# Two transformer layers on one core: where the second layer's attention, the rope stage and the head transposes stand in the instruction order

## The chip, the cores and the metric

The kernel runs on one core of a Trainium2 chip. A core has five engines that run their own instruction queues in order and meet only at semaphores: PE (TensorE, matrix products, with PEld its weight loads), DVE (VectorE), ACT (ScalarE), POOL (GpSimd, here mostly the indirect DMAs) and SP (SyncE, here the plain DMAs). The metric is device microseconds (us) of one execution; less is better.

## The reference, cut to what matters

There are 16 sequences of 512 tokens and 128 features. Two layers follow each other.

```python
xn = _layernorm(x)
x = x + _L0_attn_ref(xn, ...) + _L0_ffn_ref(xn, ...)
xn = _layernorm(x)
x = x + _L1_attn_ref(xn, ...) + _L1_ffn_ref(xn, ...)

# _L0_attn_ref: 16 query heads of width 8, 4 key/value heads, rope, length norm of q and k
x = x + global_latent_attn(rmsnorm(x, norm1_w), ...)   # causal over 512 tokens
x = x + local_gqa_attn(rmsnorm(x, norm2_w), ...)       # causal, window of 32 tokens
# _L0_ffn_ref: 8 experts of width 512 with gelu, two per token, and one shared expert
# _L1_attn_ref: one head of width 128, rope, causal softmax over 512 tokens
# _L1_ffn_ref: 8 experts of width 256, two per token, with a limit on tokens per expert
```

## The kernel before, in words

The work of 16 sequences is a software pipeline. `for k in range(-1, seqs + 2)` runs `segment_a(k)` and then `segment_b(k)` on each engine; in one iteration sequence s = k, sequence m = k - 1 and sequence l = k - 2 are in different stages. Segment A loops over the 40 units of the global attention of s (a unit is one block of 128 keys by 128 queries for one key/value head and its four query heads), and segment B over the 24 units of the local attention of m. Everything else is hung on a unit's number i: constants such as `A_SECONDS` and `B_SCORES` say for PE and ACT at which i a piece stands, and `if i == ...` says it for DVE. So the order on each engine is written out by hand, and no scheduler changes it.

The pieces that matter here:

- `exps` (ACT, L648) turns a block of scores in PSUM into probabilities. PE writes scores two units ahead.
- PE's results go to a ring of four PSUM banks (`take`, `R = 4`). `ring_order` fixes in which order they are used, and PE may use a bank only once ACT has read what stood in it four uses before. ACT reads them in the same order.
- After the loop of segment A come the four blocks of the shared expert (`hidden_shared`, `gelu_shared`) and the first four of the 15 blocks of the routed experts (`hidden`, `gelu_tile`: the first expert batch). After the loop of segment B come the other eleven, 4 to 14 (the second batch). A block's second product (`second`, L1422) accumulates in `ybank`; `second_shared` (L1435, L1438) does that for the shared expert, and `y_copy` (DVE) empties it.
- ACT has one function table at a time: exponential in the loops, gelu in the expert batches. A change of table is a row ACT_TABLE_LOAD. There are four per iteration.
- The second layer's attention of sequence l runs in segment B in four steps qt = 0 to 3, each with (qt + 1) x 128 keys: `l1_scores` (PE), a copy (ACT), `peak` (DVE, the row maximum), the exponential (ACT, L799), `l1_recip` (DVE), `l1_turn_probs` (PE transposes) with a copy (ACT), `l1_pv` (PE) with a scaled copy (ACT, L808), and `finish` (DVE) at the end.
- The next sequence s + 1 enters in segment B: `layer_moments` and `layer_norm` (DVE), `turn` of xnT (PE), `project_g` (PE), four copies (ACT, L683 and L684), then on DVE `read_g`, `rope_turn`, `rope_lengths` (with three Newton steps for the root), `rope_stack` in two halves, `pick` twice (the two experts of a token) and `count_choices`. PE's `turn_heads` (four, L1520) transposes the stack, and ACT copies it to `QKT_g`. `rank_choices` (PE) in segment A uses the counts.
- `turn_tiles` (PE, L1390) transposes the gathered tokens for the experts; ACT copies each group twice (L669, L670), and DVE takes the difference (`tiles_low`, L1020).
- A block of attention output goes `turn_sums` (PE, L1493), `divide` (DVE), `turn_out` (PE, L1500), `oT_copy` (DVE, L1117). `turn_sums` waits for the `oT_copy` of the block before.

## Time and profile before

| | us |
|---|---|
| median of 3 runs | 2118.93 (2115.95 to 2130.02) |
| the profiled execution | 2114.7, of which span 2112.9 |
| busy in the span: PE, ACT, DVE, POOL | 1758.9, 1319.6, 1110.6, 535.2 |

A period of the pipeline is read between two table loads of ACT that open segment A. A timeline row is start, duration, engine, line, operation, and in brackets the idle time ahead of it with the engine it waited for. Records of PE overlap, so two starts are further apart or closer than a duration says. Times in the text are microseconds from the start of the span.

### The profile page before, as it was taken

The page shows a single profiled execution, that of the slowest core. Times are in us where ns is not written, and L with a number is a line of the kernel's source. Part 1 is how long each engine was busy: PE and PEld are TensorE (multiplying, and loading weights), DVE is VectorE, ACT ScalarE, POOL GpSimd, SP SyncE. Part 2 cuts the span into 40 slices and gives each one's busy share as a digit, 9 for nine tenths or more (in the row PEclk, how much of TensorE's full clock was granted, in tenths as well). Part 3 has the DMA queues.
Part 4 walks back from the last instruction along what each step waited for, and adds up shares of the span by engine and source line. Part 5 has one row for each costly group of instructions (what it writes and reads, how often), then busy time and mean ns, then how long its engine had stood idle before and what let it go on. Part 6 is the DMA issues. An engine that isn't in the chain of part 4 may idle for free.

```text
span 2112.9 us, 41263 instructions
## 1 busy us (share of the span) xinstructions
PE 1758.9 (83%) x13574; PEld 1132.0 (54%) x13574; DVE 1110.6 (53%) x4381; ACT 1319.6 (62%) x2521; POOL 535.2 (25%) x548
## 2 busy tenths in 40 slices
PE   0779898979889898988889898988989897989653
PEld 0265555646465555646465555646555564647342
DVE  3344556556455556546555565546555655635332
ACT  1647576767767676666767675766767676674420
POOL 0102213122040313123031323214031312330344
PEclk9989999999999999999999999999999999999767
DMA  5101010101011010101001010101101010100212
GB/s 163 34 11 43 22 48 26 49 16 46 19 28 42 26 49 26 45 16 41 28 22 48 26 48 16 55 10 29 41 27 48 26 49 11 45 25 26 84 25 21
DMA packets 119025, 77.18 MB, mean 37 GB/s; under 512 B 18001, under 2 KB 111642, under 8 KB 118810
## 3 DMA queue, kind: packets, MB, share of 16 engines
q1 hardware_dynamic: 103722, 55.58, 9.0%
q0 software_dynamic: 15104, 18.97, 3.4%
q8 instruction: 122, 2.00, 0.4%
q14 instruction: 77, 0.63, 0.1%
HBM read 40.89 MB, written 35.73 MB: 36 GB/s over the span
## 4 chain that ended last, share of the span: by engine, by line
PE 68%; ACT 10%; DVE 9%; issue 9%; POOL 1%; DMA 1%; SPq 1%; POOLq 0%; ACTq 0%; DVEq 0%
PE bank L1471 9%; PE bank L1422 9%; PE bank L1402 9%; PE bank L1455 6%; PE bank L1493 4%; ACT probs L648 4%; PE bank L1451 4%; PE bank L1572 3%; PE bank L1399 3%; PE bank L1585 2%; PE bank L1412 2%; PE bank L1435 2%; PE bank L1507 2%; ACT pr L799 2%; PE bank L1390 1%
## 5 line engine op out<-in xcount | busy, mean ns | idle before, releaser
L648 ACT ACTIVATE probs<-bank,lift 128x512 f32<-128x512 f32 (+2 forms) x1024 | 588.0, 635 | 249.6 <-PE bank L1455 247.7
L563 POOL TENSOR_TENSOR small<-small,consts 128x4 f32<-128x4 f32 x64 | 65.6, 1025 | 1122.0 <-DVE small L1089 652.3
L1422 PE MATMUL bank<-w,hid 128*128 x1920 | 269.5, 285 | 1.5 <-DVE yo L1065 1.5
L1422 PEld LDWEIGHTS bank<-w,hid 128*128 128x128 f32 x1920 | 242.3, 197 | 45.3 <-issue 45.2
L1402 PE MATMUL bank<-xsT_hi,w_parts 128*128 128x128 f16 x1920 | 220.5, 223 | 0.5
L674 ACT ACTIVATE hid<-bank 128x512 f32<-128x512 f32 x240 | 141.7, 597 | 107.8 <-PE bank L1402 107.6
L1402 PEld LDWEIGHTS bank<-xsT_hi,w_parts 128*128 x1920 | 173.3, 97 | 44.1 <-issue 4.1
L1402 PE MATMUL bank<-xsT_lo,w_parts 128*128 128x128 f16 x960 | 193.1, 220 | 0.0
L1471 PE MATMUL bank<-probs,V_g 128*32 128x512 f32 x1280 | 172.4, 611 | 12.5 <-ACT probs L648 12.5
L1451 PE MATMUL bank<-masks,ident 128*128 128x384 f16 (+2 forms) x640 | 171.3, 351 | 6.7 <-ACT probs L648 4.0
L1111 DVE RECIPROCAL rden<-bank 96x16 f32<-96x16 f32 (+2 forms) x160 | 40.2, 251 | 233.8 <-PE bank L1493 233.7
L1493 PE MATMUL bank<-consts,oparts 128*96 128x128 f32 (+2 forms) x640 | 103.6, 285 | 62.2 <-DVE oT L1117 39.1
L572 POOL DMA_INDIRECT xs_d<-xn,slotn x128 | 138.6, 1083 | 44.4 <-issue 44.4
L583 POOL DMA_INDIRECT yg<-y_d,slotn x128 | 134.0, 1047 | 37.8 <-issue 37.8
L592 POOL DMA_INDIRECT slot_d<-entry,slot x128 | 127.6, 997 | 37.0 <-issue 37.0
L1455 PE MATMUL bank<-QKT_g 32*128 32x512 f16 x640 | 124.9, 390 | 9.9 <-ACT probs L648 9.9
L1493 PEld LDWEIGHTS bank<-consts,oparts 128*96 128x96 f32 (+2 forms) x640 | 65.9, 131 | 90.7 <-DVE oT L1117 62.0
L1117 DVE COPY oT<-bank 128x96 f32<-128x96 f32 (+2 forms) x160 | 41.7, 261 | 126.1 <-PE bank L1500 97.2
L660 ACT ACTIVATE oparts<-bank 128x384 f32<-128x384 f32 (+2 forms) x160 | 83.0, 519 | 30.0 <-PE bank L1471 29.9
L1591 PE MATMUL bank<-consts,pr 128*128 128x128 f32 x160 | 31.3, 295 | 78.4 <-ACT pr L799 78.4
L1402 PEld LDWEIGHTS bank<-xsT_lo,w_parts 128*128 x960 | 94.9, 99 | 0.0
L1399 PE MATMUL bank<-delta,bias 128*128 128x512 f16 x240 | 92.6, 386 | 2.7 <-DVE xsT_lo L1020 2.7
(248 smaller groups left out, 3361.4 us busy)
## 6 DMA issues: line engine op xcount, KB each, us to landing
xs<-xs_d SPq DMA_DIRECT2D x16, 960.0 KB, 5.1
y_d<-yo SPq DMA_DIRECT2D x48, 256.0 KB
x<-x_dram SPq DMA_DIRECT2D x16, 256.0 KB, 2.8
xn_d<-xn SPq DMA_DIRECT2D x16, 256.0 KB, 2.6
out_dram<-out_sb SPq DMA_DIRECT2D x16, 256.0 KB, 2.7
y_d<-yo SPq DMA_DIRECT2D x16, 192.0 KB
hid<-in_L_ffn_w_dram SPq DMA_DIRECT2D x1, 2048.0 KB
xs_d<-xn,slotn POOLq DMA_INDIRECT x128
```

Source lines behind the costliest of these rows:

```text
L572: g_scattered.inc(nc.gpsimd.indirect_dma_start(xs_d, bass.IndirectOffsetOnAxis(ap=slotn[:, s % 2, k * T + t:k * T + t + 1], axis=0), xn[:, ...
L583: y_gathered.inc(nc.gpsimd.indirect_dma_start(yg[:, k, t, :], None, y_d, bass.IndirectOffsetOnAxis(ap=slotn[:, s % 2, k * T + t:k * T + t ...
L592: l_scattered.inc(nc.gpsimd.indirect_dma_start(slot_d, bass.IndirectOffsetOnAxis(ap=slot[:, k, t:t + 1], axis=0), entry[:, k, t, :], None, ...
L648: evac.inc(nc.scalar.activation(probs[:, unit % (3 * KVH), 0:n], b[:, 0:n], ACT.Exp, bias=lift[:, 0:1], scale=ATT_SCALE))
L674: evac.inc(nc.scalar.activation(hid[:, hid_slot(n), :], b[:, :], ACT.Gelu, scale=1.0 / W1_SCALE))
L1399: nc.tensor.matmul(b[:, :], bias[:, bass.ds(at[n], P)], delta[:, :], start=True, stop=False)
L1402: ins = nc.tensor.matmul(b[:, c * P:(c + 1) * P], w[:, bass.ds(at[n] * HC + c * P, P)], xh[:, g % 2, k * P:(k + 1) * P], start=False, stop ...
L1422: ins = nc.tensor.matmul(ybank[:, k * P:(k + 1) * P], hid[:, hid_slot(n), c * P:(c + 1) * P], w2[:, bass.ds(at[n] * HC + c * P, P)], start ...
L1451: nc.tensor.matmul(dst[d], ident16[:, :], masks16[:, m, at0:at0 + nq].unsqueeze(1).to_broadcast([P, J, nq]), start=True, stop=False)
L1455: filled.inc(nc.tensor.matmul(dst[d], QKT[rows, J, k_off:k_off + P], QKT[rows, 0:J, q0:q0 + nq], start=not mask, stop=True))
L1471: pv.inc(nc.tensor.matmul(obank[VROWS * g:VROWS * (g + 1), 0:J * nq], V[:, vblk, g, :], probs[:, (unit + g) % (3 * KVH), 0:J * nq], start= ...
L1493: ins = nc.tensor.transpose(misc[0:nq, j * P:(j + 1) * P], oparts[:, n % 2, j * nq:(j + 1) * nq], ident)
```

## The change

The order is changed on PE, ACT and DVE, and one instruction on POOL; what is computed stays the same. The four steps of the second layer's attention (`B_SCORES`, `B_TURN_PROBS`, `B_PV`) no longer stand at i = 0 to 12 but at 1 to 22, one step after the other. The shared expert's second products go to i = 0 to 5. The rope stage on DVE is cut: the turn in halves at i = 11 and 12, the lengths at 15, two Newton steps at 16 and one at 17, the first half of the stack at 19. The second half of the stack, `finish`, `pick` and `count_choices` stand after the loop, and the head transposes stand between blocks 5 and 6 and behind the tiles of group 3 in the second batch. `layer_moments` moves to the end of segment A with a buffer of its own (`mv_x`), and the root that follows it on POOL goes ahead of another one. In segment A two `second` open the loop, three others move from i = 23 to 27 to i = 32 to 38, `rank_choices` moves from 0 to 2, and the shared expert's first two blocks go ahead of the last values product.

```diff
-A_RANKS, A_TURN_Y2, A_PROJECT_L, A_TURN_L1, A_LOGITS, A_VALUES = 0, 1, 3, 10, 12, 14
+A_RANKS, A_TURN_Y2, A_PROJECT_L, A_TURN_L1, A_LOGITS, A_VALUES = 2, 1, 3, 10, 12, 14
-A_SECONDS = {2: 4, 4: 5, 6: 6, 8: 7, 13: 8, 15: 9, 17: 10, 19: 11, 23: 12, 25: 13, 27: 14}
-B_SCORES, B_TURN_PROBS, B_PV = (0, 2, 4, 6), (3, 5, 7, 9), (6, 8, 10, 12)
-B_TURN_X, B_PROJECT_G, B_HEADS, B_TILES = 8, 10, (19, 21), (20, 22)
-B_SHARED = [1, 2, 3, 4, 5, 6, 7, 8]
-B_SECONDS = {11: 0, 13: 1, 15: 2, 17: 3}
+A_SECONDS = {0: 4, 1: 5, 4: 6, 6: 7, 13: 8, 15: 9, 18: 10, 20: 11, 32: 12, 36: 13, 38: 14}
+B_SCORES, B_TURN_PROBS, B_PV = (1, 6, 11, 16), (5, 10, 15, 20), (8, 13, 18, 22)
+B_TURN_X, B_PROJECT_G, B_TILES = 7, 9, (20, 22)
+B_SHARED = [0, 0, 1, 1, 2, 3, 4, 5]
+B_SECONDS = {9: 0, 12: 1, 15: 2, 18: 3}
...
-BA_USES = [("hid", 0, 4, 2), ("hid", 0, 6, 2), ("tiles", 0, 3, 1), ("hid", 0, 8, NT - 8)]
+BA_USES = [("hid", 0, 4, 2), ("heads_g", 1, 0, 2), ("hid", 0, 6, 2), ("tiles", 0, 3, 1), ("heads_g", 1, 2, 2), ("hid", 0, 8, NT - 8)]
...
                     power(k - 2, l_pow_in, l_pow_out, 1, small1[:, 1, :], small1[:, 0, :])
                 if has(k):
                     scatter_tokens(k)
+                if has(k + 1):
+                    power(k + 1, ln_pow_in, ln_pow_out, 1, small[:, RSTD, :], small[:, VE, :])
                 if has(k):
                     power(k, pow_in, pow_out, 1, small[:, R2, :], small[:, MS2, :])
                 if has(k + 1):
-                    power(k + 1, ln_pow_in, ln_pow_out, 1, small[:, RSTD, :], small[:, VE, :])
                     power(k + 1, ln_pow_in, ln_pow_out, 2, small[:, R1, :], small[:, E1, :])
                 if has(k + 1):
                     pool.wait_ge(xnT_sb.sem, xnT_sb.at(k + 1, 1))
...
                         act.wait_ge(xn_lo.sem, xn_lo.at(s, 1))
                         tiles_copy(s, 0)
                 if has(s):
+                    gelu_shared(s, 0)
+                    gelu_shared(s, 1)
                     oparts_copy(global_block(s, T - 1), P, global_unit(s, ENDS[T - 1]))
-                    for c in range(HC):
-                        gelu_shared(s, c)
+                    gelu_shared(s, 2)
+                    gelu_shared(s, 3)
                     for n in GROUPS[0]:
                         gelu_tile(s, n)
...
-                    for n in range(4, 8):
-                        gelu_tile(s, n)
+                    gelu_tile(s, 4)
+                    gelu_tile(s, 5)
+                if has(s + 1):
+                    heads_copy("heads_g", s + 1, 0, QKT_g)
+                    heads_copy("heads_g", s + 1, 1, QKT_g)
+                if has(s):
+                    gelu_tile(s, 6)
+                    gelu_tile(s, 7)
+                if has(s + 1):
+                    heads_copy("heads_g", s + 1, 2, QKT_g)
+                    heads_copy("heads_g", s + 1, 3, QKT_g)
+                if has(s):
...
-                    if has(m) and i == 28:
-                        y_copy(m, 3)
+                    if has(s + 1) and i == 38:
+                        layer_moments(s + 1)
+                if has(m):
+                    y_copy(m, 3)
...
                         attended_g(s)
-                    if has(l) and i == 1:
+                    if has(l) and i == 2:
                         peak(l, 0)
-                    if has(s + 1) and i == 2:
-                        layer_moments(s + 1)
-                    if has(l) and i == 3:
-                        peak(l, 1)
-                    if has(s) and i == 3:
+                    if has(s) and i == 4:
                         second_norm(s)
-                    if has(l) and i == 4:
-                        l1_recip(l, 0)
-                        peak(l, 2)
                     if has(s + 1) and i == 5:
                         layer_norm(s + 1)
                     if has(l) and i == 6:
-                        l1_recip(l, 1)
-                        peak(l, 3)
+                        l1_recip(l, 0)
+                    if has(s) and i == 6:
+                        shared_add(s)
+                    if has(s + 1) and i == 7:
+                        layer_lengths(s + 1)
                     if has(l) and i == 8:
-                        l1_recip(l, 2)
-                    if has(s) and i == 9:
-                        shared_add(s)
-                    if has(l) and i == 10:
-                        l1_recip(l, 3)
+                        peak(l, 1)
                     if has(s + 1) and i == 11:
                         read_g(s + 1)
-                        rope_turn("g", copied_g, s + 1)
+                        rope_turn("g", copied_g, s + 1, [0])
+                    if has(l) and i == 11:
+                        l1_recip(l, 1)
                     if has(s + 1) and i == 12:
+                        rope_turn("g", copied_g, s + 1, [1])
+                    if has(l) and i == 13:
+                        peak(l, 2)
+                    if has(s + 1) and i == 13:
+                        rope_add()
+                    if has(s + 1) and i == 15:
                         rope_lengths("proj_g", s + 1, small[:, EPS1, :])
-                    if has(l) and i == 14:
-                        finish(l)
-                    if has(s + 1) and i == 14:
+                    if has(l) and i == 16:
+                        l1_recip(l, 2)
+                    if has(s + 1) and i == 16:
+                        rope_roots(2)
+                    if has(s + 1) and i == 17:
+                        rope_roots(1)
+                    if has(l) and i == 18:
+                        peak(l, 3)
+                    if has(s + 1) and i == 19:
                         if has(s - 1):
                             evacuated("heads_l", s - 1, T - 1)
                         rope_stack(0, stacked_g)
-                    if has(s + 1) and i == 15:
-                        rope_stack(1, stacked_g)
-                    if has(s + 1) and i == 17:
-                        pick(chained, 0, oh)
-                    if has(s + 1) and i == 18:
-                        pick(chained, 1, oh)
-                        gate_difference(s + 1)
-                    if has(s) and i == 19:
+                    if has(s) and i == 21:
                         y_copy(s, 0)
-                    if has(s + 1) and i == 20:
-                        count_choices(s + 1)
-                    if has(s) and i == 21:
                         tiles_low(s, 1)
-                    if has(s) and i == 23:
+                    if has(l) and i == 21:
+                        l1_recip(l, 3)
+                    if has(s) and i == 22:
                         tiles_low(s, 2)
                 if has(m):
                     oT_copy(local_block(m, BLOCKS_L - 2, seqs), *LOCAL[-2][0:2])
+                if has(s + 1):
+                    rope_stack(1, stacked_g)
+                if has(m):
                     divide(local_block(m, BLOCKS_L - 1, seqs), LOCAL[-1][1])
                     oT_copy(local_block(m, BLOCKS_L - 1, seqs), *LOCAL[-1][0:2])
                 if has(s):
                     tiles_low(s, 3)
+                if has(l):
+                    finish(l)
+                if has(s + 1):
+                    pick(chained, 0, oh)
+                    pick(chained, 1, oh)
+                    gate_difference(s + 1)
+                    count_choices(s + 1)
             for k in range(-1, seqs + 2):
                 segment_a(k)
...
                 if has(s):
                     n = global_block(s, T - 1)
-                    values_g(s, UNITS_G - KVH)
                     load_ids(s)
                     hidden_shared(s, 0)
                     hidden_shared(s, 1)
-                    turn_sums(n, P)
+                    values_g(s, UNITS_G - KVH)
                     hidden_shared(s, 2)
                     hidden_shared(s, 3)
+                    turn_sums(n, P)
+                    hidden(s, 0)
                     turn_out(n, (T - 1) * P, P)
-                    hidden(s, 0)
                     hidden(s, 1)
                     attn_g.inc(project_out(T - 1, wo_g, n + 1))
                     hidden(s, 2)
...
+                if has(s + 1):
+                    turn_heads("heads_g", s + 1, 0, stacked_g)
+                    turn_heads("heads_g", s + 1, 1, stacked_g)
...
+                if has(s + 1):
+                    turn_heads("heads_g", s + 1, 2, stacked_g)
+                    turn_heads("heads_g", s + 1, 3, stacked_g)
+                if has(s):
```

What this does to the order is shown at three places of a middle iteration. The first is ACT at the end of segment B's loop; `xsT_hi` and `turned` are the copies of a tile group, `QKT_g` those of the heads, and `pr<-pr` is the exponential of step qt = 3. Before:

```order
L648 ACTIVATE probs<-bank,lift 128x128 x2
L688 ACTIVATE QKT_g<-bank 128x5x128 x2
L648 ACTIVATE probs<-bank,lift 128x128 x2
L669 ACTIVATE xsT_hi<-bank 128x512
L670 ACTIVATE turned<-bank 128x512
L660 ACTIVATE oparts<-bank 128x384
L688 ACTIVATE QKT_g<-bank 128x5x128 x2
L669 ACTIVATE xsT_hi<-bank 128x512
L670 ACTIVATE turned<-bank 128x512
L660 ACTIVATE oparts<-bank 128x128
L674 ACT_TABLE_LOAD
```

The same place after the change:

```order
L649 ACTIVATE probs<-bank,lift 128x128 x2
L670 ACTIVATE xsT_hi<-bank 128x512
L671 ACTIVATE turned<-bank 128x512
L798 ACTIVATE pr,psums<-pr,top 128x512
L665 ACTIVATE prT<-bank 128x512
L661 ACTIVATE oparts<-bank 128x384
L670 ACTIVATE xsT_hi<-bank 128x512
L671 ACTIVATE turned<-bank 128x512
L807 ACTIVATE out_sb<-bank,psums 128x128
L661 ACTIVATE oparts<-bank 128x128
L675 ACT_TABLE_LOAD
```

The head copies are gone from here, and the last step of the softmax stands between the two tile groups. The second place is DVE in the rope stage; `rt` and `rq` are the Newton steps, `oT` is `oT_copy`, `rden` and `otok` are `divide`. Before:

```order
L984 SCALAR_TENSOR_TENSOR rt<-rq 128x80
L985 TENSOR_TENSOR rt<-rt,msum 128x80
L986 SCALAR_TENSOR_TENSOR rq<-rt,rq 128x80
L1117 COPY oT<-bank 128x96
L1194 TENSOR_TENSOR out_sb<-out_sb,xl 128x512
L992 TENSOR_TENSOR qn<-t,rq 128x320
L993 CAST stack<-qn 128x40x8
L994 TENSOR_TENSOR stack<-qn,stack 128x40x8
```

After, from the first half's turn on:

```order
L972 TENSOR_TENSOR t<-qkv,consts 128x320
L977 TENSOR_TENSOR t<-qkv,consts 128x160 x2
L1132 COPY oT<-bank 128x96
L1198 TENSOR_TENSOR pr<-pr,consts 128x128
L1199 TENSOR_REDUCE top<-pr 128x1
L1200 TENSOR_SCALAR top<-top 128x1
L983 TENSOR_TENSOR t<-t 128x640
L1126 RECIPROCAL rden<-bank 96x16
L1127 TENSOR_TENSOR otok<-bank,rden 96x4x4x8
L987 TENSOR_REDUCE msum<-qn 128x80
```

An `oT_copy`, a `peak` and a `divide` now stand inside the stage, where before the whole of it came ahead of `oT_copy`. The third place is PE at the start of segment A; `masks,ident` and `QKT_g` are the scores of four units, `before` and `chosen` those of `rank_choices`, and `consts,x` is the transpose of y2. Before:

```order
L1451 MATMUL bank<-masks,ident 128x512 x2
L1455 MATMUL bank<-QKT_g 128x512 x2
L1546 MATMUL bank<-before,consts 128x40
L1547 MATMUL bank<-chosen,consts 128x32
L1513 MATMUL bank<-consts,x 128x128 x4
L1455 MATMUL bank<-QKT_g 128x512 x2
```

After (the pair ISA and MATMUL is repeated eight times, two blocks of `second`):

```order
L1478 MATMUL bank<-masks,ident 128x512 x2
L1482 MATMUL bank<-QKT_g 128x512 x2
L1449 ISA
L1449 MATMUL bank<-w,hid 128x128
L1449 ISA
L1449 MATMUL bank<-w,hid 128x128
```

Two blocks of `second`, which need no bank of the ring, now stand between the first four score blocks and the next use of the ring.

## Rows read from the trace of the kernel before

**Rows 1.** Page, parts 1 and 4: busy time by engine, and the last-ending chain.
```profile
PE 1758.9 (83%) x13574; PEld 1132.0 (54%) x13574; DVE 1110.6 (53%) x4381; ACT 1319.6 (62%) x2521; POOL 535.2 (25%) x548
...
PE 68%; ACT 10%; DVE 9%; issue 9%; POOL 1%; DMA 1%; SPq 1%; POOLq 0%; ACTq 0%; DVEq 0%
```

**Rows 2.** ACT timeline: start us, duration us, line; table loads that open segment A.
```profile
260.48 1.28 ACT L648 ACT_TABLE_LOAD   x1
...
857.46 1.28 ACT L648 ACT_TABLE_LOAD   x1
...
981.11 1.28 ACT L648 ACT_TABLE_LOAD   x1
...
1820.73 1.28 ACT L648 ACT_TABLE_LOAD   x1
```

**Rows 3.** Windows of a period: stretch, length, busy us (PE, PEld, DVE, ACT, POOL), PEclk, DMA.
```profile
980.30:1026.00 45.70, 43.95 (x315) 25.97 (x313) 26.93 (x108) 34.56 (x63) 9.88 (x10) 1.00 0.19 56
1026.00:1031.70 5.70, 3.65 (x26) 0.94 (x25) 1.37 (x5) 4.25 (x8) 0.00 (x0) 1.00 0.00 0
...
1039.30:1086.10 46.80, 37.10 (x274) 24.36 (x272) 29.20 (x123) 28.68 (x64) 20.78 (x22) 0.96 0.10 29
```

**Rows 4.** PE timeline, segment B: waits in brackets, records before and after one.
```profile
1062.76 0.63 PE L1591 MATMUL bank<-consts,pr 128*128 128x128 f32 x4 [2.16 <-ACT pr L799]
...
1067.98 0.85 PE L1471 MATMUL bank<-probs,V_l 128*32 128x384 f32 x8
...
1069.83 1.06 PE L1422 MATMUL bank<-w,hid 128*128 x8
...
1074.08 0.64 PE L1493 MATMUL bank<-consts,oparts 128*96 128x128 f32 x4 [2.60 <-DVE oT L1117]
...
1077.27 1.28 PE L1471 MATMUL bank<-probs,V_l 128*32 128x384 f32 x8
...
1080.38 0.72 PE L1520 MATMUL bank<-ident,stack 128*128 128x128 f16 x10
```

**Rows 5.** DVE timeline, segment B: first and last of the rope stage.
```profile
1066.64 0.29 DVE L1006 TENSOR_TENSOR V_g<-qkv,small 128x128 f32<-128x128 f32 x1 [1.48 <-ACT qkv L683]
...
1073.49 0.24 DVE L986 SCALAR_TENSOR_TENSOR rq<-rt,rq 128x80 f32<-128x80 f32 x1
1073.77 0.26 DVE L1117 COPY oT<-bank 128x96 f32<-128x96 f32 x1
```

**Rows 6.** Windows around two PE waits, columns as in Rows 3.
```profile
1061.00:1066.00 5.00, 3.24 (x23) 2.77 (x24) 0.70 (x3) 3.93 (x10) 3.81 (x5) 1.00 0.06 16
...
1074.00:1077.00 3.00, 2.92 (x16) 2.18 (x16) 2.86 (x12) 0.00 (x0) 2.39 (x3) 0.63 0.09 21
```

**Rows 7.** PE timeline, start of segment A in two iterations.
```profile
983.14 0.42 PE L1546 MATMUL bank<-before,consts 128*128 128x40 f32 x2 [1.07 <-ACT probs L648]
...
985.20 1.16 PE L1422 MATMUL bank<-w,hid 128*128 x8
...
861.77 2.08 PE L1422 MATMUL bank<-w,hid 128*128 x8
```

**Rows 8.** ACT timeline, segment B: copies and exponentials of the second layer.
```profile
1061.78 0.74 ACT L799 ACTIVATE pr<-pr,top 128x512 f32<-128x512 f32 x1
1062.39 0.22 ACT L799 ACTIVATION_READ_ACCUMULATOR pr<-pr,top 128x1 f32 x1
1063.42 0.60 ACT L664 ACTIVATE prT<-bank 128x512 f32<-128x512 f32 x1 [0.81 <-PE bank L1591]
1064.01 1.05 ACT L648 ACTIVATE probs<-bank,lift 128x384 f32<-128x384 f32 x2
1065.32 0.50 ACT L683 ACTIVATE qkv<-bank 128x400 f32<-128x400 f32 x1 [0.26 <-PE bank L1528]
1065.72 0.43 ACT L684 ACTIVATE qn<-bank 128x320 f32<-128x320 f32 x1
...
1082.98 0.60 ACT L669 ACTIVATE xsT_hi<-bank 128x512 f16<-128x512 f32 x1 [0.31 <-PE bank L1390]
```

46 lines of the change are left out of this document (22 added, 24 removed).

## The prediction

> **What bounds the kernel now.** I read the page first. PE is busy for 83% of the span and is 68% of the chain that ended last, ACT and DVE are 10% and 9% of it [rows 1]. So it is PE's time, with waits in it that other engines make. The loads of ACT's table that open segment A give the period: from 260.48 to 1820.73 there are 13 of them, (1820.73 - 260.48) / 13 = 120.0 us each [rows 2]. One of them is longer, from 857.46 to 981.11, 123.65 us.
>
> The windows of one period show where PE waits [rows 3]. In the 45.70 us of segment A's loop up to the tiles it is busy for 43.95 and waits for 1.75; in the next 5.70 us, up to the shared expert, it waits for 2.05; in the 46.80 us of segment B's loop it is busy for 37.10 and waits for 9.7. The two expert batches have hardly a wait. So what a change of order can give is 13.5 us a period at the very most, and segment B has most of it.
>
> Within segment B the timeline of PE shows two kinds of wait [rows 4]. At 1062.76 it waited 2.16 us for the exponential of the second layer's softmax (L799); there are four such steps in the first half of the loop, and each goes PE, ACT, DVE, ACT, PE. At 1074.08 it waited 2.60 us for an oT copy. DVE shows why [rows 5]: the rope stage runs without a break from 1066.64, its last Newton step starts at 1073.49, and the oT copy that PE needs stands behind it, at 1073.77. ACT is busy for 28.68 of the 46.80 us and DVE for 29.20 [rows 3], so neither is full.
>
> The long wait has a second price. After 2.16 us the granted clock was still 1.00 (2.4 GHz), after 2.60 us the next 3 us had 0.63, most of it at 1.2 GHz [rows 6]. Eight records of the local values product took 1.28 us there and 0.85 us before [rows 4]. A mean of 0.63 over 3 us is 2.2 us at the low level, and it went on a little beyond; I take 3.5 us in all, in which the work took 1.28 / 0.85 = 1.5 times as long: 1.2 us lost, an estimate.
>
> **The change part by part.** The numbers of one kind of instruction stay, so PE's work stays, and the sum is one of waits.
>
> *Segment B.* PE's busy 37.10 us lose the 1.2 us of the slow clock, if it does not fall, and the four head transposes, 0.72 us for a pair of blocks [rows 4], 1.4 in all less the overlap of records, say 1.1. That leaves 34.8 us. Then I followed the new order on the three engines, each instruction behind what releases it, with the durations of these rows, and found six waits of PE:
> 1. Transposed probabilities of step 1. ACT makes four copies of the projections (0.50 and 0.43 a pair), two probabilities (1.05) and then the exponential [rows 8]. Two of the copies lie under PE's second half. What remains behind the last projection is 0.9 + 1.05 + 0.6 = 2.6 us, and PE has about 1.1 us of scores and sums to do: 1.5.
> 2. Step 2: the exponential is behind one pair of probabilities, and a block of `second` (1.06 [rows 4]) covers most: 0.5.
> 3. Sums of block 3 behind the copy of the last scores: 0.6.
> 4. Step 3: its exponential stands behind both copies of tile group 1. Two copies at 0.60 with overlap are 1.1, and the exponential takes 0.74 and 0.22 more [rows 8]: 2.05.
> 5. Sums of block 4 behind the copy of prT (0.60 [rows 8]) and one of oparts: 1.0.
> 6. `turn_out` of block 4: DVE's `divide` for it is behind `tiles_low` of group 2, and that is behind ACT's two copies, 1.1 + 0.7 + 0.55, less two products of PE: 1.2.
>
> Together 6.85, where the loop had 9.7. The shared expert's products, moved to the start, cover the load of the exponential's table, so no wait stands there. The loop then takes 34.8 + 6.9 = 41.7 us against 46.8: 5.1 saved.
>
> *The second batch* gets the head transposes, 1.1 us of PE, and ACT their copies, which lie under the blocks of `hidden`. Net of segment B: 4.0 us saved. DVE has `finish`, `pick` and `count_choices` behind the last `tiles_low`, 4 us; only `rank_choices` waits for them, and by my count DVE is through about 3 us ahead of segment A. If that cover were gone it would cost what is late.
>
> *Segment A, start.* PE waits 1.07 us for probabilities and ACT's table at 983.14, and 0.5 us a little later [rows 7]. Two blocks of `second` (1.16 us for the one at 985.20) fill that; behind them about 0.5 us remain, since the projection now waits for the copy of y2T. Saved: 1.1. `rank_choices` is 2 us later, and so the scatter and the load of the tokens; these are turned some 20 us behind their landing, so nothing waits.
>
> *Segment A, end.* Three `second` are taken out of the stretch with the rotations, where ACT then is the slower one, about 1.0 us of new wait; they cover the waits ahead of the shared expert, 2.05 us less 1.1 for loading the expert numbers, which stay. Saved: nothing to speak of, 0.0 to 0.4, I take 0.2.
>
> *`layer_moments`, POOL.* Two microseconds of DVE go where DVE idles, and the root is ready before segment B. They free DVE around step 0. Bound: nothing to 0.5 us; I take nothing.
>
> Sum of a full period: 4.0 + 1.1 + 0.2 = 5.3. My six waits have no margin for the handing over between engines, 0.04 to 0.14 us each that I counted only in part; for some 12 of them on the way I take off 0.7: 4.6 us. Full periods are k = 2 to 15, 14 of them: 64 us. Iterations 0 and 1 lack the second layer and have the rope stage bare ahead of the head transposes: 4 and 4 us, an estimate from the 7 us of the stage [rows 5] with two `hidden` blocks now ahead of the transposes.
> The period from 857.46 was 3.7 us longer than the mean because the clock fell at its start: the block of `second` took 2.08 us there, 1.16 in the other [rows 2, 7]. I saw two such periods, and both began at a wait that is filled now: 6 us. In the last iteration the four softmax steps run bare one after the other, 3 to 6 us longer, under the load of the slot table that follows: nothing to 3, I take 1. Total 64 + 8 + 6 - 1 = 77. Against the profiled execution of 2114.7 us that is 2038; the median of the runs shown is 2118.9, 4 us more, within their spread. I say 2038.
>
> **The rivals.**
> (a) *The clock falls in segment B all the same.* The waits 4, 5 and 6 stand within 7 us, 4.25 us of waiting together. For it: at 861.77 the clock was low after waits of only about 1 us [rows 7]. Against it: 1061 to 1066 has 1.76 us of waits in 5 us and kept 1.00 [rows 6]. If it falls for some 6 us of work, that work takes half as long again, 3 us; the saving drops from 4.6 to 1.6: 14 x 1.6 + 13 = 35, so about 2080. The Trainium skill (TensorE: Matmul & The Clock Gate, "A second HAM failure mode: psum-queue depth-cycling") says that short idle times between groups of matmuls are enough for the clock to swing between its two levels; by that rule this would be the likely case, and the trace agrees in rows 7 and disagrees in rows 6.
> (b) *More is hidden than I count.* If waits 3, 5 and 6 vanish because ACT and DVE run ahead of my count, 2.8 us more a period: 77 + 39 = 116, 1999.
> (c) *No change.* The parts moved to the end of segment A and into the second batch delay ACT or DVE there by as much as segment B saves. For it: the 1.0 us of new wait where three `second` left, and DVE's 4 us of tail. Against it: ACT and DVE have about 18 us free each in segment B [rows 3]. 2100 to 2120.
> (d) *Slower: the softmax steps wait for themselves.* Each step's scores now stand behind the probabilities of the step before, so on PE's in-order queue a whole step can lie bare: scores, copy, maximum, exponential, transposes, about 4 us. Three such would be 12 us in place of my 4.0 (waits 1, 2 and 4), so the period grows by 8.0 - 4.6 = 3.4: 2114.7 + 14 x 3.4 - 13 = 2149. The sign turns once the three waits pass 9.5 us together (4.0, the 4.6 saved and 0.9 for the 13 us of the rest). Against it: 5 units lie between two steps, each about 2 us of PE.
>
> **How the numbers follow.** Forecast 0.60 (2012 to 2062), (a) 0.16, (b) 0.11, (c) 0.07, (d) 0.06. The likeliest gives 2038. The range takes in most of (a) and of (b), 1993 to 2086, and leaves (c), (d) and the far ends out, about 0.2. About 1% (21 us) is what a measurement of this kernel can tell from no change. Faster by over 1% (under 2098): 0.60 + 0.16 + 0.11, and nothing of (c): 0.87. Within 1%: 0.08. Slower: 0.05, which is (d) less its part within 1%.
>
> **What would show it.** Right: two table loads that open segment A stand about 115 us apart; no wait of 2 us for the oT copy behind the rope stage; the waits listed above at L1618's exponentials (the old L1591), the longest of them, 2 us, behind the tile copies; no wait at the first `rank_choices`; the clock at 1.00 through segment B. Wrong: a clock of 0.5 to 0.8 late in segment B (rival a), PE waiting for DVE's `divide` or `oT_copy` for over 2 us, waits in the second batch for ACT's head copies, or a gap at the start of segment A for `count_choices`.

## The result and the profile after

The changed kernel takes 2010.6 us (median of 4 runs, 2007.16 to 2011.5), the kernel before 2117.44 (4 runs beside them). The ratio is 0.9497, interval 0.9454 to 0.954. The forecast was 2038 in a range of 1993 to 2086, so the time lies in the range and 27 us below the forecast. (The profiled executions, 2114.7 and 2011.5 us, give 26 us; the sums below go by them.)

Parts 1 and 4 of the page of the changed kernel, which answer to [rows 1]:

```profile
span 2009.7 us, 41290 instructions
PE 1741.1 (87%) x13574; PEld 1126.5 (56%) x13574; DVE 1106.2 (55%) x4381; ACT 1311.6 (65%) x2521; POOL 540.7 (27%) x548
PE 75%; ACT 11%; issue 6%; DVE 4%; DMA 1%; POOL 1%; SPq 1%; POOLq 0%; ACTq 0%; DVEq 0%
```

The span fell by 103.2 us. PE's busy time fell by 17.8 of these (1758.9 to 1741.1) with the same 13574 matmuls; the other 85.4 are idle time of PE. This split (busy time, and span less busy time) is used on every run below. The busy time holds what a low clock costs, but not that alone. The windows over the 13 periods that the next rows mark off, columns as in [rows 3], first the kernel before, then the changed one:

```profile
260.48:1820.73 1560.25, 1383.36 (x10909) 888.79 (x10907) 872.57 (x3497) 1063.73 (x2041) 401.60 (x417) 0.98 0.11 33
```

```profile
250.26:1722.56 1472.30, 1372.43 (x10909) 887.13 (x10907) 867.29 (x3494) 1056.81 (x2041) 408.92 (x416) 0.98 0.12 35
```

The granted clock is 0.98 in both; the clock stood at its low level for 61 us of these periods in either, and PE was busy for 61 and 53 of them. So the clock is worth at most 4 of the 10.9 us that PE is busy for less here, and the rest comes with the order of the matmuls; how, no run takes apart. Over the whole span the granted clock was 0.957 before and 0.961 after. With only the levels 1.2 and 2.4 GHz that makes 182 and 157 us at the low one (an estimate, 2 x 0.043 x 2112.9 and 2 x 0.039 x 2009.7). What runs there takes at most twice as long, so the 25 us less are worth at most 12.5 of the 17.8.

ACT's timeline, the table loads that open segment A (start, duration), the first of them, two neighbours and the last, which answer to [rows 2]:

```profile
250.26 1.28 ACT L649 ACT_TABLE_LOAD   x1
...
929.32 1.28 ACT L649 ACT_TABLE_LOAD   x1
...
1042.69 1.28 ACT L649 ACT_TABLE_LOAD   x1
...
1722.56 1.28 ACT L649 ACT_TABLE_LOAD   x1
```

The 13 periods take (1722.56 - 250.26) / 13 = 113.25 us; they took 120.0, or 119.45 without the two in which the clock was low at the start of segment A. So 10.2 us were saved up to the first of these loads (260.48 to 250.26), 87.95 in the 13 periods and 5.0 behind the last.

Windows of one period, columns as in [rows 3]: segment A's loop, its end, segment B's loop, and two stretches late in it.

```profile
928.50:974.30 45.80, 44.52 (x315) 24.80 (x313) 29.15 (x124) 36.66 (x68) 10.16 (x10) 1.00 0.18 52
974.30:979.00 4.70, 4.58 (x35) 2.63 (x32) 2.71 (x14) 3.48 (x5) 1.04 (x1) 1.00 0.14 42
985.20:1027.20 42.00, 35.43 (x253) 23.57 (x251) 22.68 (x87) 27.46 (x63) 20.14 (x21) 0.96 0.10 26
1017.00:1022.00 5.00, 2.41 (x22) 1.17 (x19) 2.66 (x9) 3.19 (x9) 3.71 (x4) 1.00 0.19 53
1022.00:1025.00 3.00, 2.40 (x12) 2.40 (x13) 0.00 (x0) 0.85 (x3) 0.00 (x0) 0.54 0.01 0
```

Segment B's loop takes 42.0 us, 46.8 before [rows 3]. Segment A with the first batch takes 56.7 (928.50 to 985.20) against 59.0, and the second batch about 14.7 against 13.7. The clock still falls late in segment B, to 0.54 of full speed in these 3 us, most of it at 1.2 GHz.

PE's timeline there, which answers to [rows 4]: the six waits, and two records at the low clock.

```profile
1004.26 0.41 PE L1618 MATMUL bank<-consts,pr 128*128 128x128 f32 x2 [1.39 <-ACT pr L798]
...
1010.71 0.52 PE L1618 MATMUL bank<-consts,pr 128*128 128x128 f32 x3 [0.36 <-ACT pr L798]
...
1014.88 0.61 PE L1520 MATMUL bank<-consts,oparts 128*96 128x128 f32 x4 [0.89 <-ACT oparts L661]
...
1020.81 0.63 PE L1618 MATMUL bank<-consts,pr 128*128 128x128 f32 x4 [2.03 <-ACT pr L798]
1022.60 1.06 PE L1520 MATMUL bank<-consts,oparts 128*96 128x128 f32 x4 [1.16 <-ACT oparts L661]
1023.45 1.06 PE L1417 MATMUL bank<-consts,xs 128*128 128x128 f32 x4
...
1027.03 0.30 PE L1527 MATMUL bank<-consts,otok 96*128 96x96 f32 x1 [0.66 <-DVE otok L1127]
```

The same product of sums took 0.61 us at 1014.88 and 1.06 at 1022.60. No wait for oT is left. DVE's timeline shows why, and answers to [rows 5]: the copy of oT stands between two Newton steps, behind the second.

```profile
1013.02 0.24 DVE L1001 SCALAR_TENSOR_TENSOR rq<-rt,rq 128x80 f32<-128x80 f32 x1
1013.29 0.26 DVE L1132 COPY oT<-bank 128x96 f32<-128x96 f32 x1
1013.47 0.23 DVE L999 SCALAR_TENSOR_TENSOR rt<-rq 128x80 f32<-128x80 f32 x1
```

Segment A's waits, PE's timeline, which answers to [rows 7] and to the 2.05 us of [rows 3]: at the start none, one in the middle, and none ahead of the shared expert.

```profile
930.21 2.05 PE L1449 MATMUL bank<-w,hid 128*128 x16
932.10 0.60 PE L1540 MATMUL bank<-consts,x 128*128 128x128 f32 x4
...
959.08 0.39 PE L1482 MATMUL bank<-QKT_g 32*128 32x512 f16 x2 [0.79 <-ACT QKT_l L689]
...
974.35 2.05 PE L1449 MATMUL bank<-w,hid 128*128 x16
976.52 0.59 PE L1439 MATMUL bank<-xnT_hi,w_parts 128*128 128x512 f16 x2
```

### The profile page after: what moved, and what is told of

Read it like the earlier page. It is cut to its first block, busy times and chain, and to the rows that moved or that the text cites. A ratio compares the mean times of both kernels' runs of the same rounds, so it can differ in the third digit from the quotient of the medians.

```text
span 2009.7 us, 41290 instructions
## 1 busy us (share of the span) xinstructions
PE 1741.1 (87%) x13574; PEld 1126.5 (56%) x13574; DVE 1106.2 (55%) x4381; ACT 1311.6 (65%) x2521; POOL 540.7 (27%) x548
## 4 chain that ended last, share of the span: by engine, by line
PE 75%; ACT 11%; issue 6%; DVE 4%; DMA 1%; POOL 1%; SPq 1%; POOLq 0%; ACTq 0%; DVEq 0%
PE bank L1498 11%; PE bank L1429 10%; PE bank L1449 9%; PE bank L1482 6%; PE bank L1478 5%; ACT probs L649 4%; PE bank L1520 4%; PE bank L1462 3%; PE bank L1599 3%; PE bank L1426 3%; PE bank L1439 2%; PE bank L1534 2%; PE bank L1612 2%; PE bank L1547 2%; PE bank L1527 2%
## 5 line engine op out<-in xcount | busy, mean ns | idle before, releaser
L1449 PE MATMUL bank<-w,hid 128*128 x1920 | 255.6, 279 | 0.3 <-DVE acc L1114 0.3
L1449 PEld LDWEIGHTS bank<-w,hid 128*128 128x128 f32 x1920 | 231.3, 192 | 33.0 <-issue 32.9
L1478 PE MATMUL bank<-masks,ident 128*128 128x384 f16 (+2 forms) x640 | 165.5, 340 | 5.7 <-ACT probs L649 3.5
L1035 DVE TENSOR_TENSOR xsT_lo<-turned,xsT_hi 128x512 f16<-128x512 f32 x64 | 42.2, 659 | 156.1 <-ACT turned L671 156.1
L1482 PEld LDWEIGHTS bank<-QKT_g 32*128 32x128 f16 x640 | 30.1, 91 | 114.7 <-issue 56.2
```

The lines of the kernel that those rows point to most:

```text
L1449: ins = nc.tensor.matmul(ybank[:, k * P:(k + 1) * P], hid[:, hid_slot(n), c * P:(c + 1) * P], w2[:, bass.ds(at[n] * HC + c * P, P)], start ...
L1478: nc.tensor.matmul(dst[d], ident16[:, :], masks16[:, m, at0:at0 + nq].unsqueeze(1).to_broadcast([P, J, nq]), start=True, stop=False)
L1482: filled.inc(nc.tensor.matmul(dst[d], QKT[rows, J, k_off:k_off + P], QKT[rows, 0:J, q0:q0 + nq], start=not mask, stop=True))
```

## The experiments

In the short diffs the lines are those of the kernel named. A regular period is one without a low clock at a place where most periods have none.

**1 and 2: each half alone.** First the kernel before with segment A's part alone:

```diff
-A_RANKS, A_TURN_Y2, A_PROJECT_L, A_TURN_L1, A_LOGITS, A_VALUES = 0, 1, 3, 10, 12, 14
+A_RANKS, A_TURN_Y2, A_PROJECT_L, A_TURN_L1, A_LOGITS, A_VALUES = 2, 1, 3, 10, 12, 14
-A_SECONDS = {2: 4, 4: 5, 6: 6, 8: 7, 13: 8, 15: 9, 17: 10, 19: 11, 23: 12, 25: 13, 27: 14}
+A_SECONDS = {0: 4, 1: 5, 4: 6, 6: 7, 13: 8, 15: 9, 18: 10, 20: 11, 32: 12, 36: 13, 38: 14}
...
                     load_ids(s)
                     hidden_shared(s, 0)
                     hidden_shared(s, 1)
+                    values_g(s, UNITS_G - KVH)
```

> The kernel before with only segment A changed as in the change: ranks two units later, eight of the eleven blocks of second at other units, the last copy of y after the loop, the order of the shared expert and the expert numbers at the end. Segment B stays as it was. Theory from the two traces: segment A with the first batch is 2.3 us shorter per period and two periods no longer begin with a slow clock (6 to 7 us): 14 x 2.3 + 2 for the first two iterations + 6 = 40, so 2070 to 2080. The rival, my terms on record (1.1 at the start, 0.2 at the end): 14 x 1.3 + 6 = 24, about 2090. If segment A's gain exists only because segment B hands over differently, 2105 or more.

The counterpart is the changed kernel with the same lines of segment A put back:

> The changed kernel with segment A as before (ranks first, the blocks of second, the copies of y, the shared expert's order at the end), the counterpart of the run with segment A's part alone. Theory: the parts add, so a period is 113.3 + 2.35 = 115.6 us, and 16 x 2.35 = 38 more than the changed kernel, about 2048, 6 more where periods begin with a slow clock. If the gain of segment B exists only with segment A's, 2070 or more.

Measured: segment A alone 2107.28 us (before 2121.41; ratio 0.9943, 0.9906 to 0.998); all but segment A 2072.88 (before 2115.93; 0.9818, 0.9778 to 0.9857). The span and PE's busy time, from part 1 of the two pages, segment A alone first:

```profile
span 2099.2 us, 41263 instructions
PE 1774.0 (85%) x13574; PEld 1139.9 (54%) x13574; DVE 1112.7 (53%) x4381; ACT 1314.2 (63%) x2521; POOL 539.1 (26%) x548
```

```profile
PE 1764.7 (85%) x13574; PEld 1148.8 (55%) x13574; DVE 1107.5 (53%) x4381; ACT 1318.6 (64%) x2521; POOL 536.2 (26%) x548
```

PE's idle time is 2099.2 - 1774.0 = 325.2 us in the first and, with a span of 2070.4, 305.7 in the second, against 354.0 before and 268.6 after. So the halves take 28.8 and 48.3 us of idle time away, 77.1 together, and the whole change 85.4: the waits nearly add. The busy time does not: it rises by 15.1 and 5.8, and falls by 17.8 with both. The clock does not add either: it was granted at 0.949 and 0.941 in these two, 0.957 before and 0.961 after, which makes about 214 and 244 us at the low level against 182 and 157 (the same estimate as above). The regular periods are 117.1 and 115.8 us, 2.4 and 3.6 below 119.45, and 6.2 is what the whole change took off. But the first kernel has periods of 119 to 126 us among them, and the second of 119 to 121. Windows of the first (columns as before) show the longest, 614.96 to 741.00, in segment B:

```profile
676.00:682.00 6.00, 5.91 (x23) 2.86 (x22) 3.30 (x20) 2.36 (x7) 1.01 (x1) 0.50 0.00 0
...
679.00:699.00 20.00, 18.92 (x77) 11.14 (x78) 7.18 (x28) 7.17 (x18) 1.01 (x1) 0.58 0.05 14
```

PE was busy there with hardly a break, and up to about 696 at 1.2 GHz. The wait ahead of it was this one:

```profile
673.47 0.49 PE L1587 MATMUL bank<-rot 128*128 128x128 f32 x2 [1.12 <-ACT probs L648]
```

In the kernel before the same wait was followed by a full clock; its wait on PE's timeline, and a window around it:

```profile
1041.99 0.49 PE L1585 MATMUL bank<-rot 128*128 128x128 f32 x2 [1.12 <-ACT probs L648]
```

```profile
1041.00:1047.00 6.00, 4.50 (x27) 3.02 (x27) 3.18 (x19) 4.59 (x12) 1.68 (x2) 1.00 0.00 1
```

Both expectations were right on the regular period and wrong on the time, by 20 to 30 us each. The times alone, 2107 and 2073, fall where the two rivals on record stood (2105 or more, 2070 or more: a half gains only together with the other); the idle time and the regular periods show that each half does take its waits away by itself, and that its gain is lost at a low clock. I had the clock as a fixed price of a place.

**3 to 5: the parts of segment B.** VectorE's rope stage in one piece again, in the changed kernel:

```diff
-                        rope_turn("g", copied_g, s + 1, [0])
+                        rope_turn("g", copied_g, s + 1)
...
-                    if has(s + 1) and i == 13:
                         rope_add()
-                    if has(s + 1) and i == 15:
                         rope_lengths("proj_g", s + 1, small[:, EPS1, :])
+                        rope_roots(3)
```

> The changed kernel with VectorE's rope stage in one piece again (turn of all heads at unit 11, addition, lengths and all roots at unit 12); all else as changed. Theory that the short pieces matter: the oT copy waits behind 7 us of stage as before, TensorE waits 2 to 3 us for it, so 14 x 2.2 = 30 more: 2035 to 2045, and the clock falls behind that wait. Rival, the spread of the attention steps alone did it: the stage now lies across no copy that TensorE needs, under 0.4 us per period, 2010 to 2016.

The attention steps at the old units, in the changed kernel (`peak` and `l1_recip` with them):

```diff
-B_SCORES, B_TURN_PROBS, B_PV = (1, 6, 11, 16), (5, 10, 15, 20), (8, 13, 18, 22)
+B_SCORES, B_TURN_PROBS, B_PV = (0, 2, 4, 6), (3, 5, 7, 9), (6, 8, 10, 12)
```

> The changed kernel with the second layer's four attention steps at the old units (scores 0, 2, 4, 6; transposed probabilities 3, 5, 7, 9; values 6, 8, 10, 12; maxima and reciprocals accordingly). Theory: of the 6.5 us of waits that segment B has now, the two for an exponential (1.4 and 2.0) and parts of the others go, and the old ones in the first half (4.7 us) come back: 0.5 to 2 us more per period, 2017 to 2040. Rival, with the rope stage in pieces the old places would do as well or better: 2000 to 2012. Also here: whether TensorE's clock still falls at the end of the loop, which it should not by the theory that waits 3 to 6 bring it down.

And both:

> The changed kernel with both the attention steps at their old units and VectorE's rope stage in one piece; what stays are segment A's part and the head transposes, stack and choices in the second expert batch. If the two costs found apart (2.9 and 5.0 us a period) add: 121.2 a period, about 2125, above the kernel before. Theory that moving the head transposes by itself saves in segment B what it costs in the second batch: as the kernel before with segment A's part, 117 to 119 a period, 2065 to 2095.

Measured: 2058.87, 2078.37 and 2110.61 us, with 116.1, 118.2 and 120.7 us a period (means over the 13). The first two are 14 and 38 us above the ranges that I gave. The price of each is 2.9 and 5.0 us a period, the clock's part included, of both 7.5. So they nearly add, and the theory that the rest of segment B's edit is neutral was wrong: with segment A's part and the moved head transposes, but the old attention and the old stage, the seven periods with the least time at a low clock take 119.7, where a regular period with segment A's part alone has 117.1. The kernel with both old keeps not only the moved head transposes, but also the second half of the stack, `finish`, the choices, the shared expert's products and the blocks of `second` at their new places; which of these costs the 2.6 us no run takes apart. The waits of one period of each, PE's timeline; first the stage in one piece:

```profile
1033.02 0.64 PE L1514 MATMUL bank<-consts,oparts 128*96 128x128 f32 x4 [2.35 <-DVE oT L1132]
```

then the attention at the old units:

```profile
1040.88 0.52 PE L1616 MATMUL bank<-consts,pr 128*128 128x128 f32 x3 [1.95 <-ACT pr L798]
...
1049.05 0.63 PE L1616 MATMUL bank<-consts,pr 128*128 128x128 f32 x4 [1.81 <-ACT pr L798]
...
1060.88 0.64 PE L1518 MATMUL bank<-consts,oparts 128*96 128x128 f32 x4 [1.57 <-DVE oT L1132]
1065.86 0.61 PE L1518 MATMUL bank<-consts,oparts 128*96 128x128 f32 x4 [1.71 <-ACT oparts L661]
1069.42 0.42 PE L1525 MATMUL bank<-consts,otok 96*128 96x96 f32 x1 [2.16 <-DVE otok L1127]
```

then both:

```profile
1063.65 0.64 PE L1512 MATMUL bank<-consts,oparts 128*96 128x128 f32 x4 [3.38 <-DVE oT L1132]
```

The stage in one piece brings the old wait back at nearly its old size (2.35; 2.60 in [rows 4]), and with the old attention it is 3.38. The clock fell behind it in seven of the 13 periods, not in the one shown. With the old attention the second half of the loop has nothing of it to cover PE, and waits of 1.6 to 2.2 us stand at three places where the changed kernel has at most 1.16 for the same products. The clock falls there as well; I had expected that it would not.

**6 and 7: the load of the expert numbers.** In the kernel before:

```diff
-                    values_g(s, UNITS_G - KVH)
                     load_ids(s)
+                    values_g(s, UNITS_G - KVH)
```

> The kernel before with one line moved: the load of the expert numbers on TensorE ahead of the last values unit of segment A instead of behind it. Theory that the 1.11 us without a releaser is this load, exposed because TensorE has nothing queued behind it: ahead of the values unit it runs while the unit waits for its probabilities (0.78 us), so 0.7 to 1.0 us an iteration, 2102 to 2108. Rival, that the numbers only arrive at that time or the gap is something of the shared expert's products: no change, and the gap stands where it was.

The reverse in the changed kernel, where two blocks of `second` and the values unit then stand ahead of the load:

> The changed kernel with one line moved: the last values unit of segment A stands ahead of the load of the expert numbers on TensorE again instead of behind the shared expert's products. Theory that this wait is hidden by products which are still queued when TensorE's sequencer loads the numbers: it stays hidden here too, since values_g and the seconds are ahead of it, so under 0.3 us a period, 2008 to 2015. Rival, the place behind the values unit is what costs 1.1 us per iteration in the kernel before: 16 x 1.1 = 18 more, about 2028.

Measured: 2156.57 us in the kernel before, where I expected 2102 to 2108: 2% slower than unedited (1.0234, 1.0159 to 1.0309); and 2014.9 in the changed one, 4 us above 2010.6 and within the spread. The gap itself went as expected; PE's timeline of the edited kernel before:

```profile
1040.57 1.06 PE L1471 MATMUL bank<-probs,V_g 128*32 128x512 f32 x8 [0.78 <-ACT probs L648]
1041.56 0.61 PE L1412 MATMUL bank<-xnT_hi,w_parts 128*128 128x512 f16 x2
```

Nothing stands between the two; before, 1.11 us did, without a releaser. In the reversed changed kernel there is no gap either. So the gap is the load, and what it costs depends on what stands beside it: behind the values unit it lies bare in the kernel before, and with a wait of 0.78 us behind it there, or with products of `second` ahead of it in the changed kernel, it does not show. That queued products are what covers it is my reading; no run varies their number. Why was the first slower? Part 1 of its page:

```profile
PE 1791.6 (84%) x13574; PEld 1167.4 (55%) x13574; DVE 1110.7 (52%) x4381; ACT 1316.9 (62%) x2521; POOL 535.9 (25%) x548
```

Busy time is 32.7 us more, idle time (2140.1 - 1791.6 = 348.5) 5.5 less. The loss is all in the busy time, with a granted clock of 0.942 against 0.957. The idle time falls by less than the 16 gaps of 1.11 us, 17.8, since in the period of the window below, with a full clock late in segment B, waits of 0.55 and 0.76 us stand there that a period of the kernel before does not have. Behind the last values unit PE is 1.1 us earlier, segment B has the same wait of 2.16 us, and now the clock falls at it in 8 of the 13 periods; one window of a period in which it does, behind that wait at 578.66:

```profile
578.00:583.00 5.00, 4.34 (x19) 3.77 (x20) 0.70 (x3) 2.77 (x7) 3.93 (x6) 0.67 0.10 26
```

The kernel before had 1.00 there [rows 6]. In eleven of the 13 periods the clock also fell at the start of segment A.

**8 to 12: what is left to gain.** The changed kernel once more as the measure, and four edits of it. The second tile group one unit later:

```diff
-B_TURN_X, B_PROJECT_G, B_TILES = 7, 9, (20, 22)
+B_TURN_X, B_PROJECT_G, B_TILES = 7, 9, (21, 22)
```

> The changed kernel with the second group of tiles turned one unit later (B_TILES 21 in place of 20), so that ScalarE's last exponential of the second layer stands ahead of the copies of the tiles. Theory that these copies make the 2.03 us wait: it falls to 0.7 or less, and 1.3 us per period go, 14 x 1.3 = 18: about 1992. If the wait was also what brings TensorE's clock down, another 1.2 us per period: about 1975, and the clock stays at its upper level to the end of the loop. Rival: the copies, now behind the exponential, make the sums of the last two blocks or the division wait by the same amount, 2005 to 2012.

With, in VectorE's program, the low parts behind the division:

```diff
-                    if has(s) and i == 22:
+                    if has(s) and i == 23:
                         tiles_low(s, 2)
```

> The kernel with the second tile group one unit later, and now also VectorE's low parts of the third group behind the division of the fourth block; the scores stay as in the changed kernel. With the first edit alone the wait for the division grew from 0.66 to 1.79 us; here it should go: 111.0 to 110.6 us a period with a clock that falls, 109.5 if it does not. Theory that the step from the single edits to both (112.1 to 108.1 us a period) is the division's wait (1.8) and the clock (1.2 to 1.5): this kernel gives about 1970, and the 1.39 us wait is then worth the rest. Rival, that only the removal of every wait over 1 us keeps the clock up: then it still falls here, about 1978.

The third step's scores earlier:

```diff
-B_SCORES, B_TURN_PROBS, B_PV = (1, 6, 11, 16), (5, 10, 15, 20), (8, 13, 18, 22)
+B_SCORES, B_TURN_PROBS, B_PV = (1, 6, 10, 16), (5, 11, 15, 20), (8, 13, 18, 22)
-B_SECONDS = {9: 0, 12: 1, 15: 2, 18: 3}
+B_SECONDS = {9: 0, 11: 1, 15: 2, 18: 3}
```

> The changed kernel with the scores of the third attention step one unit earlier, its neighbour's transposed probabilities one unit later, behind a block of second that moves one unit ahead. Theory: the 1.39 us wait for the exponential goes and nothing takes its place, 14 x 1.3 = 18: about 1992. Rival: the block of second only moves its cover, and the later waits for oparts or an exponential grow by what is saved, 2005 to 2012.

All three edits:

> Both of the two edits before, and VectorE's low parts of the third tile group behind the division of the fourth block. Sum of the parts, if the waits are independent: 1.3 + 1.3 + 0.4 us per period, 42 in all: about 1968, and with a clock that no longer falls about 1955. Rival: the waits are one chain behind ScalarE's queue, and removing one moves it to the next; then no better than the better of the two, 1990.

And the measure:

> The changed kernel once more, as it is, on the chip on which the next three run, as their measure: 2007 to 2016. TensorE's clock falls near the end of segment B in most of its periods; a period in which it doesn't should be about 1 us shorter.

| kernel | median us | us a period | longest wait in segment B | busy, idle of PE in the span |
|---|---|---|---|---|
| changed | 2012.55 | 112.9 | 2.03 | 1733.7, 271.3 |
| scores early | 2005.85 | 112.5 | 2.03 | 1751.7, 254.6 |
| tiles later | 1993.17 | 112.1 | 1.79 | 1731.3, 261.9 |
| tiles later, low parts behind | 1955.33 | 109.2 | 1.39 | 1714.1, 236.5 |
| all three | 1939.67 | 108.1 | 0.89 | 1713.6, 218.3 |

(The medians are of all runs, the last column is of the profiled one, which for the changed kernel took 2006.83 us.) The single edits did what was expected of the waits: 1.39 us became 0.27 with the scores, and with the tiles 2.03 became 0.54, but the division's wait grew to 1.79 (0.66 in the first profile of the changed kernel, 0.22 in most periods of the profile in this table), the rival's mechanism. So the tiles' time, 1993.17 where 1992 was expected, is in part luck: 9.4 us of idle time went, not 18. The scores gave 2005.85 where 1992 was expected. The edit of the low parts took the division's wait away too. Then the clock fell in none of the 13 periods, and both kernels have some 20 us less of busy time than the changed one. Both came in faster than any time that I had expected of them (1970 or 1978, and 1955 to 1990); the period of the first, 109.2 us, is near the 109.5 expected for a clock that does not fall. The idle time of all three edits is 53.0 us less. The ratio of all three to the kernel before is 0.9163 (0.9073 to 0.9252). What segment B still waits for, PE's timeline with all three edits:

```profile
980.75 0.63 PE L1618 MATMUL bank<-consts,pr 128*128 128x128 f32 x4 [0.54 <-ACT pr L798]
...
982.53 0.61 PE L1520 MATMUL bank<-consts,oparts 128*96 128x128 f32 x4 [0.72 <-ACT oparts L661]
```

and the clock there, windows of the same kernel, of one segment B and then of all 13 periods:

```profile
949.00:989.00 40.00, 37.20 (x296) 25.50 (x297) 24.39 (x92) 29.25 (x66) 20.52 (x21) 1.00 0.10 27
...
243.98:1649.48 1405.50, 1349.62 (x10909) 869.74 (x10907) 866.80 (x3494) 1050.06 (x2042) 411.57 (x416) 1.00 0.13 37
```

So 13 periods at a full clock take 1349.6 us of busy time, 22.8 less than the 1372.4 of the changed kernel. Here the busy time does give the price of the clock nearly alone, since most of the order is the same.

Scores early shows the other side: it took 16.7 us of idle time away and got 18.0 of busy time back, since the clock fell in 12 of 13 periods and stayed low for more of the work. With the tiles later, a wait of 1.78 or 1.79 us came in all periods but one (2.14), and the clock was 0.60 behind one and 1.00 behind another:

```profile
1019.00:1023.00 4.00, 4.00 (x36) 3.48 (x35) 2.17 (x9) 1.24 (x3) 0.00 (x0) 0.60 0.00 0
...
1243.00:1247.00 4.00, 4.00 (x48) 3.33 (x49) 2.53 (x10) 2.12 (x4) 0.00 (x0) 1.00 0.00 0
```

The periods of these two, 112.4 and 111.1 us, put the fall at about 1.3 us.

## Why the prediction was right, and where it was 26 us short

**The six waits of segment B: right.** Forecast 1.5, 0.5, 0.6, 2.05, 1.0 and 1.2, 6.85 in all; measured 1.39, 0.36, 0.89, 2.03, 1.16 and 0.66, 6.49 in all, each at the product and behind the engine that was named. The edit of the tiles confirms the cause given for the longest, and the whole rope stage the cause given for the old wait of 2.60.

**The clock of segment B: wrong, and small.** I took 1.2 us a period for a clock that would stay up. It fell in all 13 periods, as the first rival said. That rival priced the fall at 3 us; in the second profile of the changed kernel, periods with a fall take 112.5 to 113.7 us and two without take 112.5, so it cost 0 to 1.2, where I had expected a period without a fall to be 1 us shorter. The wait for the division shows how a fall can cost nothing. PE's timeline of that profile, a period with a fall and one without:

```profile
1247.15 0.42 PE L1527 MATMUL bank<-consts,otok 96*128 96x96 f32 x1 [0.22 <-DVE otok L1127]
...
1359.61 0.30 PE L1527 MATMUL bank<-consts,otok 96*128 96x96 f32 x1 [1.27 <-DVE otok L1127]
```

The slow products used up a wait that stands there otherwise: DVE sets when this product starts. The loop took 42.0 us against a forecast of 41.7, so of the 5.1 forecast 4.8 came: 3.1 of waits (forecast 2.9) and 1.7 of busy time (37.10 to 35.43; forecast 2.3). The mean clock of the loop was 0.96 in both kernels, so of the two terms of the busy time the clock's 1.2 gave back about nothing, and taking the head transposes out, with the rest of the new order, gave more than the 1.1 of its own term. The rule of the Trainium skill (TensorE: Matmul & The Clock Gate, "A second HAM failure mode: psum-queue depth-cycling") leaned the right way here.

**The second batch: right.** 1.0 more, forecast 1.1.

**Segment A: the step that failed.** Forecast 1.3 (1.1 at the start, 0.2 at the end), measured 2.3 to 2.4. At the start both waits went, 1.57 us, where I left 0.5. At the end I wrote that 1.1 us for loading the expert numbers "stay". They do not. PE's timeline of the kernel before, the wait for probabilities and the time without a releaser (`issue`) that the forecast kept:

```profile
1029.56 1.06 PE L1471 MATMUL bank<-probs,V_g 128*32 128x512 f32 x8 [0.78 <-ACT probs L648]
1031.73 0.59 PE L1412 MATMUL bank<-xnT_hi,w_parts 128*128 128x512 f16 x2 [1.11 <-issue]
```

Both went, 1.11 and 0.78 us, and the new wait for three moved `second` is 0.79, forecast 1.0. With the load moved alone the 1.11 us goes as well, and in the kernel with all but segment A's part, where the load stands at its old place, it is back in all 16 sequences.

**The handing over: not needed.** I took 0.7 us a period off; the six waits came out 0.36 us shorter than listed, with their handovers.

The sum of a regular period was thus 4.6 and came to 6.2: 13 times 1.6 is 21 of the 26 us. The rest: iterations 0 and 1 gave 10.2 (forecast 8), the two periods with a low clock 7.35 (forecast 6), the stretch behind the last load 5.0 (forecast 4.6 - 1). Together 103.2 against 77. Some of the 10.2 is chance: the table load one iteration ahead of 260.48 stands at 154.93 in the kernel before and at 150.96 in the one that differs from it by the moved load of the numbers, and at 150.06 and 147.04 in two profiles of the changed kernel.

**What the forecast hid.** It booked those two periods as a fixed 6 us of segment A. The halves alone gave 14 and 43 us, not the 40 and 68 that I expected of them, since with the waits that each leaves the clock falls more often and stays low for longer. That the whole change came out near its sum since it thinned the waits in both segments is my reading; that the clock would spare it was luck as far as the forecast goes.

**The rivals.** (b) named nearly the right time (1999) for a reason that did not come: waits 3, 5 and 6 stayed, 2.71 us against the 2.8 listed, and the extra gain is segment A's. (c) and (d) fell: no delay was passed into segment A, and the softmax steps wait 1.39, 0.36 and 2.03 us, 3.8 in all, where (d) wanted 12.

## What to carry to other kernels

Compare PE's busy time and the granted clock between two orders of the same instructions before anything else. Idle time is waits; busy time moves with the clock, and a little with the order itself (the attention at the old units has 1.4 us less of it than the kernel before, at a lower clock, 0.947 against 0.957). Waits taken apart from each other nearly add up; the clock's part does not, so an edit that removes a microsecond can lose two, and the last edit of a row can bring more than the ones before it. When a register load for PE costs about a microsecond, put it where PE has products queued or waits anyway, and when an engine's long stage is cut, put the cuts where the copies that PE needs fall due.

## What the runs showed of the hardware

The same wait does not always bring the same clock. Behind 2.16 us the granted clock was 1.00 in the kernel before and 0.67 in the one that reached the wait 1.1 us sooner after its last values unit; behind 1.79 us it was 0.60 and 1.00 in two periods of one kernel; and behind 1.12 us it was 1.00 in one kernel and stayed at 0.5 in another through some 20 us of nearly unbroken work (676 to 696). What decides it is open; I made no run that varies it alone. Its whole cost was larger than thought: 1713.6 us of busy time when it never falls in a period, 1741.1 in the changed kernel, 1758.9 before, 1791.6 at the worst, for the same 13574 matmuls, the part of the order itself included. The changed kernel with the reversed order of the load shows it at small scale, with 0.90 in the 106 us ahead of the first period, where the changed kernel has 0.98 (144 to 250). Its first period begins 8.4 us later, and 6.5 of these were lost in that stretch (106.7 us between two loads against 100.2), though its later periods are as short, 113.1:

```profile
152.00:258.00 106.00, 98.20 (x768) 61.78 (x767) 51.14 (x200) 69.91 (x127) 20.79 (x22) 0.90 0.11 32
```

The load of the expert numbers takes about 1.11 us bare, 16 times in the kernel before, and shows only as time without a releaser.
